# Three transfers of the smallest distances issued by ScalarE, with new stage orders on all engines

### What does this kernel compute?

```python
h = tok(x)                              # decay filter, two projections
h = h + attn0(layernorm(h))             # "f": 16 heads of 16, causal, every fourth key masked
h = h + ffn0(layernorm(h))              # "ff": 1024 hidden, rounded to 8-bit floats
# "g": attention by distance
d2   = maximum(q2[..., :, None] + k2[..., None, :] - 2.0 * qk, 1e-12)
attn = softmax(-sqrt(d2), axis=-1)
h = h + (attn @ v) @ wo.T + bo          # on layernorm(h)
# gated projection, top one of 8 experts, at most 100 tokens each over all sequences
h = h + combine @ (dispatch @ h @ w_expert + b_expert)
```

### What was edited?

The stages `g_near` and `g_nb` of SyncE, which store the transposed smallest distances and load them back, become part of ScalarE's list: ScalarE issues the store right after it has written `near16`, then evicts `g_t2`, then waits for the store and issues the two loads. The waits are the same. All lists but SyncE's have a new order and new lags.

```diff
--- before.py
+++ after.py
@@ -73,35 +73,35 @@
 
 PLAN = {
     "sync": [("tok_x", 0), ("f_m", 1), ("g_q", 2), ("g_k", 2), ("g_ql", 2), ("g_kl", 2), ("g_sq", 2),
-             ("f_q", 0), ("f_k", 0), ("f_ql", 0), ("f_kl", 0), ("g_near", 2), ("g_nb", 2), ("out", 3)],
-    "gpsimd": [("f_x6", 2), ("f_x7", 2), ("g_r", 3), ("f_r", 1), ("f_x0", 1), ("f_x1", 1), ("f_x2", 1),
-               ("f_x3", 1), ("g_p", 2), ("f_x4", 1), ("f_x5", 1)],
-    "scalar": [("g_b5", 3), ("ff_a1", 2), ("g_e0", 3), ("ff_a2", 2), ("g_e1", 3), ("ff_a3", 2), ("g_e2", 3),
-               ("g_e3", 3), ("f_m", 1), ("g_d5", 3), ("g_s", 2), ("g_b6", 3), ("g_b7", 3), ("g_d6", 3),
-               ("f_b0", 1), ("f_b1", 1), ("g_t", 2), ("f_b2", 1), ("tok_s", 0), ("g_v0", 3), ("g_d7", 3),
-               ("f_b3", 1), ("g_q", 2), ("g_sqq", 2), ("g_k", 2), ("g_e4", 3), ("f_b4", 1), ("g_e5", 3),
-               ("g_e6", 3), ("g_e7", 3), ("f_v0", 1), ("g_sq", 2), ("f_b5", 1), ("f_b6", 1), ("tok_h", 0),
-               ("f_b7", 1), ("g_v1", 3), ("g_u", 3), ("f_v1", 1), ("g_b0", 2), ("f_t", 0), ("g_b1", 2),
-               ("g_o", 3), ("f_q", 0), ("g_b2", 2), ("g_d0", 2), ("f_k", 0), ("f_u", 1), ("g_t2", 3), ("g_b3", 2),
-               ("f_o", 1), ("g_m", 2), ("g_near", 2), ("g_b4", 2), ("f_t2", 1), ("route", 3), ("g_d1", 2),
-               ("g_d2", 2), ("g_d3", 2), ("g_d4", 2), ("ff_a0", 1)],
-    "tensor": [("f_a5", 1), ("ff_b", 2), ("g_b6", 3), ("f_m", 1), ("g_v0", 3), ("g_b7", 3), ("f_w", 1),
-               ("f_b0", 1), ("f_b1", 1), ("tok_s", 0), ("g_t", 2), ("f_b2", 1), ("g_q", 2), ("f_b3", 1),
-               ("g_k", 2), ("f_b4", 1), ("f_b5", 1), ("tok_h", 0), ("f_b6", 1), ("f_v0", 1), ("g_sq", 2),
-               ("g_v1", 3), ("f_b7", 1), ("g_w", 2), ("g_n0", 3), ("g_n1", 3), ("g_a0", 2), ("f_v1", 1),
-               ("g_u", 3), ("g_a1", 2), ("g_a2", 2), ("g_o", 3), ("g_a3", 2), ("f_t", 0), ("g_b0", 2),
-               ("f_n0", 1), ("g_b1", 2), ("g_a4", 2), ("f_n1", 1), ("f_q", 0), ("g_b2", 2), ("g_a5", 2),
-               ("f_k", 0), ("f_u", 1), ("g_a6", 2), ("g_t2", 3), ("g_a7", 2), ("f_o", 1), ("g_b3", 2),
-               ("moe0", 3), ("moe1", 3), ("g_near", 2), ("g_b4", 2), ("f_t2", 1), ("f_a0", 0), ("f_a1", 0),
-               ("count", 3), ("ff_a0", 1), ("f_a2", 0), ("g_b5", 2), ("ff_a1", 1), ("f_a3", 0), ("ff_a2", 1),
-               ("ff_a3", 1), ("f_a4", 0)],
-    "vector": [("g_d3", 3), ("f_a4", 1), ("f_a5", 1), ("ff_b", 2), ("g_s", 2), ("g_y", 2), ("f_w", 1),
-               ("g_d4", 3), ("g_d5", 3), ("g_d6", 3), ("g_d7", 3), ("g_q", 2), ("g_k", 2), ("tok_h", 0),
-               ("g_sq", 2), ("f_y", 0), ("g_w", 2), ("g_n0", 3), ("g_n1", 3), ("g_a0", 2), ("g_a1", 2),
-               ("g_a2", 2), ("g_a3", 2), ("g_o", 3), ("g_a4", 2), ("f_n0", 1), ("f_n1", 1), ("g_z", 3),
-               ("f_q", 0), ("g_a5", 2), ("f_k", 0), ("g_a6", 2), ("g_a7", 2), ("f_o", 1), ("g_m", 2), ("moe0", 3),
-               ("f_z", 1), ("moe1", 3), ("route", 3), ("f_a0", 0), ("f_a1", 0), ("count", 3), ("f_a2", 0),
-               ("g_d0", 2), ("f_a3", 0), ("g_d1", 2), ("g_d2", 2)],
+             ("f_q", 0), ("f_k", 0), ("f_ql", 0), ("f_kl", 0), ("out", 3)],
+    "gpsimd": [("f_x3", 1), ("f_x4", 1), ("f_x5", 1), ("f_x6", 1), ("f_x7", 1), ("g_r", 2), ("f_r", 0),
+               ("g_p", 1), ("f_x0", 0), ("f_x1", 0), ("f_x2", 0)],
+    "scalar": [("g_d3", 3), ("ff_a0", 2), ("g_d4", 3), ("g_e0", 3), ("ff_a1", 2), ("g_b5", 3), ("ff_a2", 2),
+               ("ff_a3", 2), ("g_e1", 3), ("g_e2", 3), ("g_e3", 3), ("g_d5", 3), ("g_e4", 3), ("g_s", 2),
+               ("g_b6", 3), ("tok_s", 0), ("g_d6", 3), ("g_t", 2), ("g_b7", 3), ("f_m", 1), ("g_v0", 3),
+               ("g_e5", 3), ("g_q", 2), ("g_sqq", 2), ("g_k", 2), ("g_d7", 3), ("g_e6", 3), ("f_b0", 1),
+               ("f_b1", 1), ("g_e7", 3), ("g_sq", 2), ("tok_h", 0), ("f_b2", 1), ("g_v1", 3), ("f_b3", 1),
+               ("f_b4", 1), ("f_b5", 1), ("f_b6", 1), ("g_u", 3), ("f_b7", 1), ("f_v0", 1), ("g_b0", 2),
+               ("f_v1", 1), ("g_o", 3), ("g_b1", 2), ("f_t", 0), ("g_d0", 2), ("g_d1", 2), ("f_u", 1), ("f_q", 0),
+               ("g_m", 2), ("g_b2", 2), ("g_near", 2), ("g_t2", 3), ("g_nb", 2), ("f_o", 1), ("f_k", 0),
+               ("g_b3", 2), ("g_d2", 2), ("f_t2", 1), ("g_b4", 2), ("route", 3)],
+    "tensor": [("ff_b", 2), ("f_a2", 1), ("f_a3", 1), ("g_v0", 3), ("g_b6", 3), ("tok_s", 0), ("f_a4", 1),
+               ("f_a5", 1), ("g_t", 2), ("g_b7", 3), ("f_m", 1), ("g_q", 2), ("g_k", 2), ("tok_h", 0),
+               ("f_b0", 1), ("f_b1", 1), ("g_w", 2), ("f_b2", 1), ("f_b3", 1), ("g_sq", 2), ("g_v1", 3),
+               ("f_w", 1), ("f_b4", 1), ("g_n0", 3), ("f_b5", 1), ("g_n1", 3), ("g_a0", 2), ("g_a1", 2),
+               ("f_v0", 1), ("g_a2", 2), ("f_b6", 1), ("g_u", 3), ("f_b7", 1), ("g_a3", 2), ("g_o", 3),
+               ("g_b0", 2), ("g_a4", 2), ("f_v1", 1), ("g_a5", 2), ("g_b1", 2), ("f_n0", 1), ("f_n1", 1),
+               ("f_t", 0), ("g_a6", 2), ("g_a7", 2), ("f_u", 1), ("f_q", 0), ("g_b2", 2), ("f_o", 1),
+               ("g_near", 2), ("g_t2", 3), ("f_k", 0), ("g_b3", 2), ("moe0", 3), ("moe1", 3), ("g_b4", 2),
+               ("f_t2", 1), ("g_b5", 2), ("ff_a0", 1), ("count", 3), ("ff_a1", 1), ("ff_a2", 1), ("ff_a3", 1),
+               ("f_a0", 0), ("f_a1", 0)],
+    "vector": [("f_a2", 1), ("g_s", 2), ("f_a3", 1), ("g_y", 2), ("f_a4", 1), ("f_a5", 1), ("g_d5", 3),
+               ("g_d6", 3), ("g_q", 2), ("g_k", 2), ("g_d7", 3), ("tok_h", 0), ("g_sq", 2), ("f_y", 0),
+               ("g_w", 2), ("f_w", 1), ("g_n0", 3), ("g_n1", 3), ("g_a0", 2), ("g_a1", 2), ("g_a2", 2),
+               ("g_a3", 2), ("g_o", 3), ("g_a4", 2), ("g_a5", 2), ("f_n0", 1), ("f_n1", 1), ("g_a6", 2),
+               ("g_a7", 2), ("g_m", 2), ("g_z", 3), ("f_q", 0), ("f_o", 1), ("f_z", 1), ("f_k", 0), ("moe0", 3),
+               ("moe1", 3), ("route", 3), ("g_d0", 2), ("g_d1", 2), ("count", 3), ("g_d2", 2), ("g_d3", 2),
+               ("g_d4", 2), ("f_a0", 0), ("f_a1", 0), ("ff_b", 1)],
 }
 LAST = max(lag for plan in PLAN.values() for _, lag in plan)
 LAG = {eng: dict(plan) for eng, plan in PLAN.items()}
@@ -537,21 +537,6 @@
                     for n, part in enumerate((nh_, nl_)):
                         sp.dma_start(g.Q[ROWM + n:ROWM + n + 1, :, :], part[0:NH, :]).then_inc(g_stack.sem, 16)
                         sp.dma_start(g.K[ROWM + 2 + n:ROWM + 3 + n, :, :], part[32:32 + NH, :]).then_inc(g_stack.sem, 16)
-                if stage == "g_near":
-                    sp.wait_ge(g_n16.sem, g_n16.at(b))
-                    settled(sp)
-                    for part in g_nb:
-                        sp.wait_ge(part.sem, part.before(b))
-                        settled(sp)
-                    sp.dma_start(near_d, near16[:, :]).then_inc(g_nd.sem, 16)
-                if stage == "g_nb":
-                    sp.wait_ge(g_nd.sem, g_nd.at(b))
-                    settled(sp)
-                    sp.wait_ge(g_shift.sem, g_shift.before(b))
-                    settled(sp)
-                    for n in range(2):
-                        sp.dma_start(nearb[:, n * NH // 2:(n + 1) * NH // 2, :],
-                                     bass.AP(near_d.tensor, n * NH // 2 * T, [[0, P], [T, NH // 2], [1, T]])).then_inc(g_nb[n].sem, 16)
                 if stage == "out":
                     sp.wait_ge(m_out.sem, m_out.at(b, 1))
                     settled(sp)
@@ -731,6 +716,20 @@
                     ac.wait_ge(g_nd.sem, g_nd.before(b))
                     await_result(ac, stage, b)
                     ac.activation(near16[:, :], gen.bank(stage)[0:NH, 0:T], ACT.Copy).then_inc(g_n16.sem, 1)
+                    ac.wait_ge(g_n16.sem, g_n16.at(b))
+                    settled(ac)
+                    for part in g_nb:
+                        ac.wait_ge(part.sem, part.before(b))
+                        settled(ac)
+                    ac.dma_start(near_d, near16[:, :]).then_inc(g_nd.sem, 16)
+                if stage == "g_nb":
+                    ac.wait_ge(g_nd.sem, g_nd.at(b))
+                    settled(ac)
+                    ac.wait_ge(g_shift.sem, g_shift.before(b))
+                    settled(ac)
+                    for n in range(2):
+                        ac.dma_start(nearb[:, n * NH // 2:(n + 1) * NH // 2, :],
+                                     bass.AP(near_d.tensor, n * NH // 2 * T, [[0, P], [T, NH // 2], [1, T]])).then_inc(g_nb[n].sem, 16)
                 if stage.startswith("f_b"):
                     n2 = int(stage[3:])
                     slot = 2 * n2 % NPF
```

### What did one profiled run look like?

One profiled execution on the slowest core, in us unless ns is written; L12 is line 12 of the kernel. 1 busy time (PEld: TensorE's weight loads), 2 busy tenths in 40 slices (PEclk: granted clock), 3 DMA queues, 4 the chain that ended last, 5 costly groups with the idle time before them and its releaser, 6 DMA issues.

```text
span 1052.7 us, 23966 instructions
## 1 busy us (share of the span) xinstructions
PE 927.2 (88%) x7913; PEld 729.8 (69%) x7915; DVE 783.7 (74%) x1714; ACT 713.3 (68%) x1249; POOL 248.4 (24%) x600
## 2 busy tenths in 40 slices
PE   8769799999999999999999999999999999887734
PEld 4547587778777777777787777877777777665412
DVE  5244777979697987879797978879797979675642
ACT  1124486778779596867788695968677886857470
POOL 2112213040504032230405041321404050410000
PEclk9899999999999999999999999999999999998965
DMA  3830312323232123223232321232232323201110
GB/s 87 199 43 17 46 51 38 85 31 89 31 77 41 31 72 46 62 31 89 31 89 31 76 43 31 68 47 64 31 89 31 89 32 74 37 3 52 30 50 10
DMA packets 50986, 57.24 MB, mean 54 GB/s; under 512 B 7666, under 2 KB 46604, under 8 KB 50956
## 3 DMA queue, kind: packets, MB, share of 16 engines
q1 hardware_dynamic: 50956, 56.86, 26.3%
HBM read 26.73 MB, written 4.24 MB: 29 GB/s over the span
## 4 chain that ended last, share of the span: by engine, by line
PE 43%; ACT 18%; DVE 18%; issue 17%; DMA 2%; SPq 1%; POOL 0%; DVEq 0%; ACTq 0%; POOLq 0%
PE bank L1032 10%; PE bank L825 7%; PE bank L862 6%; ACT gpr L765 5%; ACT fpr L742 3%; PE bank L1041 3%; PE pair L959 3%; DVE g_ext L1219 3%; PE bank L843 2%; PE pair L947 2%; PE bank L834 2%; ACT gpr L762 2%; DVE g_stats L1124 2%; PE bank L1009 1%; PE pair L941 1%
## 5 line engine op out<-in xcount | busy, mean ns | idle before, releaser
L616 POOL TENSOR_SCALAR_AFFINE_SELECT fpr<-fpr 96x192 f32<-96x192 f32 (+1 forms) x512 | 168.9, 369 | 122.8 <-ACT fpr L742 122.8
L759 ACT ACTIVATE gpr<-pair 128x1004 f32<-128x1004 f32 x128 | 127.4, 1009 | 90.2 <-PE pair L991 87.3
L1231 DVE SCALAR_TENSOR_TENSOR gpr<-gpr,nearb 128x1004 f32<-128x1004 f32 x128 | 158.4, 1279 | 33.9 <-ACT gpr L762 26.3
L1219 DVE TENSOR_REDUCE g_ext<-pair 128x4 f32<-128x1004 f32 x128 | 150.0, 1195 | 15.0 <-PE pair L959 15.0
L765 ACT ACTIVATE gpr<-gpr 128x1004 f32<-128x1004 f32 x128 | 129.5, 1069 | 5.2 <-DVE gpr L1231 5.0
L762 ACT ACTIVATE gpr<-gpr 128x1004 f32<-128x1004 f32 x128 | 128.0, 1038 | 0.0
L1032 PE MATMUL bank<-f_yt,w 128*128 128x251 f32 x512 | 119.9, 384 | 0.0
L627 POOL TENSOR_TENSOR g_hb<-g_h,row_go 128x512 f32<-128x512 f32 x16 | 20.3, 1270 | 396.5 <-DVE res L1304 396.5
L742 ACT ACTIVATE fpr<-pair 96x764 f32<-96x764 f32 x128 | 100.8, 814 | 5.7 <-PE pair L981 5.3
L1032 PEld LDWEIGHTS bank<-f_yt,w 128*128 128x128 f32 x512 | 95.0, 193 | 9.4
L991 PE MATMUL pair<-g_Q,g_K 128*128 128x251 f16 x512 | 77.3, 274 | 7.1 <-ACT gpr L759 5.1
(11 more groups left out here) (206 smaller groups left out, 2010.9 us busy)
## 6 DMA issues: line engine op xcount, KB each, us to landing
nearb<-near_scratch SPq DMA_DIRECT2D x32, 502.0 KB, 5.0
f_Q<-f_qh SPq DMA_DIRECT2D x32, 128.0 KB, 3.4
f_K<-f_kh SPq DMA_DIRECT2D x32, 128.0 KB, 3.8
g_Q<-g_qh SPq DMA_DIRECT2D x32, 128.0 KB, 3.5
g_K<-g_kh SPq DMA_DIRECT2D x32, 128.0 KB, 4.2
xs<-in_x SPq DMA_DIRECT2D x16, 128.0 KB
f_Q<-f_ql SPq DMA_DIRECT2D x16, 128.0 KB, 4.3
f_K<-f_kl SPq DMA_DIRECT2D x16, 128.0 KB, 4.6
```

The costliest lines, as they stand in the source:

```text
L616: ins = po.affine_select(out=t, in_=t, compare_op=ALU.is_ge, fill=0.0, base=base, pattern=[[0, 2], [step_, t.shape[2]]], channel_multiplie ...
L759: ac.activation(slots, sco.bank(stage)[:, :, 0:2 * T], ACT.Ln).then_inc(g_log.sem, 1)
L1219: ve.tensor_reduce(g.ext[:, :, 2 * n2:2 * n2 + 2].rearrange("p k j -> p j k"), sco.bank(stage)[:, :, 0:2 * T].rearrange("p h (k t) -> p h ...
L1231: ve.scalar_tensor_tensor(t, t, CLOSEST, shift[:, None, :].to_broadcast([P, 2, 2 * T]), ALU.max, ALU.subtract).then_inc(g_shift.sem, 1)
```

### How fast was the old version?

| | |
|---|---|
| median time | 1057.5 us |
| time of the profiled execution | 1054.41 us, span 1052.7 us |
| TensorE busy | 927.2 us, 88% |
| VectorE busy | 783.7 us, 74% |
| ScalarE busy | 713.3 us, 68% |
| GpSimd busy | 248.4 us, 24% |
| chain that ended last | TensorE 43%, ScalarE 18%, VectorE 18%, issue 17%, DMA 2% |

### What did the forecast say?

The prediction took TensorE to bound the loop, with dependencies ruling the ends. From 1057.5 us it took 13 for the new orders and added 5 for the issue on ScalarE, giving 1050 us, range 1033 to 1067.

### What happened to the run time?

The edit cost 1.3% of the run time.

The changed kernel takes 1070.7 us (median of four runs, 1070.2 to 1071.5) against 1057.3 us before. The ratio is 1.0129, with a 95% interval of 1.0111 to 1.0146: slower by 1.3%, and outside the predicted range of 1033 to 1067 us.

The account below looks back on a forecast made before the run.

Parts of the forecast that it names:

- TensorE bounds the loop and the rest is dependencies: Loop: TensorE is busy 189.23 of 200 us, idle 10.8; no arithmetic is removed; at the two ends dependencies rule.
- The issue costs 1.2 us of ScalarE per sequence: ScalarE: three DMA issues per sequence, 19 us over sixteen; slack absorbs most, a quarter comes on the path, +5 us.
- New orders win back 1 us of 3.1 us idle per turn: Loop: the new orders recover about 1 us of TensorE's idle time per turn, 13 us over thirteen turns.
- The ends are unchanged: Before and behind the loop: the prediction counted no change in time there.
- The strongest way to the other side: ScalarE's hold and issues delay logarithms and evictions whose buffers TensorE needs: +19 us without recovery, 1076 us; slower given 0.33.

### Why was the prediction wrong?

The kernel is slower for two reasons, one in the loop and one in the fill. A turn is here the time from one sequence's result to the next; it took 58.0 us in the kernel before and usually 58.4 in the changed one. The profiled executions lie 16.8 us apart, the medians 13.4.

**In the loop, ScalarE holds for its own store in front of a norm that TensorE needs, and behind that stands a second limit of the same length.** ScalarE issues the store, evicts one bank, then idles 1.2 us until the store has landed (2.04 us after its issue) and issues two loads (0.84 us) before the logarithm of the first layer's second norm. The variance was there at 549.24 us, the norm starts at 551.43, and TensorE waits 1.4 us in each turn before the transposition behind it. What it waits for last is the bank: the transposition takes over that of the key projection, and both engines read this bank only behind the norm. VectorE had the normalised values at 553.39 us and the bank free at 554.19. With only a quarter of the loads' bytes, the new orders took 1029.9 us, with a turn of 56.5 us and a time ratio of 0.977, when SyncE issued, and 1067.8 us, with a usual turn of 58.4 us and 1.0115, when ScalarE issued: this difference of 38 us is the price of the issue on ScalarE, the hold included. The old orders show it as well, and without leaving bytes out: with the issue alone moved to ScalarE they went from 58.0 to 59.3 us per turn and to 1079.2 us, 2.2% above the kernel before (1055.6 us on the same chip).

**The second limit hid this from the simplest test.** In the new orders the first layer's key projection stands right behind the smallest distances, so its pieces reach the DMA engines together with 1 MB of `nearb`. With all bytes and SyncE issuing, the last piece landed 9.7 us after its issue instead of 4.6, TensorE waited 1.86 us per turn for it, and the time stayed at 1068.5 us. With the loads left on ScalarE but placed behind the key projection in its list it was the same: the wait at the transposition went, the last piece landed 9.9 us after its issue, TensorE waited 1.7 us per turn for it, and the kernel took 1063.9 us. A quarter of the bytes took the second wait away, and the ratio with SyncE issuing went from 1.0109 to 0.9770. Either limit alone holds the usual turn near 58.4 us, above the 58.0 of before; over twelve turns, with two slower ones, that is 7.5 of the 16.8 us between the two profiles.

**In the fill, TensorE waits 4.7 us for the second sequence's input** with two of six stages of the first sequence's maxima still to do, and the matmuls behind it run mostly at 1.2 instead of 2.4 GHz (mean granted clock 0.53 from 40 to 60 us). With that input issued ahead of five loads of weights, the changed kernel took 1063.1 us, a ratio of 1.0071 instead of 1.0129, and the mean clock of that stretch was 0.96. The late input, with the low clock behind it, is therefore about 6 us of the 13.4.

Point by point:

- *TensorE bounds the loop and the rest is dependencies.* Right. It is busy for 379.1 of 400 us before and 375.65 after, with no work added.
- *The issue costs 1.2 us of ScalarE per sequence, and a quarter of it, 5 us in all, comes on the path, since ScalarE has 53 us of slack in 200.* This step failed. In place of 5 us the issue on ScalarE cost 24 us in the old orders and 38 us in the new ones with a quarter of the bytes; in the new orders with all bytes the second limit hid it, and moving the issue back to SyncE won 0.2%, which is within the noise. The size of the issue was right, 0.40 us for one load. But slack is an average; what counted was which stage stood behind the hold. Here that was a norm whose transposition TensorE reaches a few stages later. The hold itself, 1.2 us of standing for the landing, was named and not priced.
- *New orders win back 1 us of 3.1 us idle per turn.* This term of 13 us failed too: the turn became 0.4 to 0.7 us longer, not 1 us shorter. The sign can be right: without the hold and without three quarters of the loads' bytes the turn is 1.5 us shorter than that of before, though the kernel before was not run with fewer bytes, so that the orders' own share of this isn't shown. The gain was booked as a property of the orders, and it depends on where transfers meet. With all bytes nothing of it was measured.
- *The ends are unchanged.* Wrong, and the largest single omission: the first result came 11.2 us later in the profile, 2.8 of them from the first microseconds, and what lies behind the loop was 1.9 us shorter. The new list of TensorE shows the second sequence's filter among the first sequence's maxima, and a look at what SyncE had issued ahead of that input would have found the wait.
- *The strongest way to the other side: ScalarE holding and issuing delays the stages behind it, 1076 us.* That was the mechanism: the logarithm of a norm and the eviction of the key projection, whose bank TensorE needs, came late. The figure lies near that for the old orders (1079.2 us) by luck, since it prices the three issues and not the hold.

The Trainium skill states in "DMA: Bandwidth & Descriptors", section "Issuing engines are not separate DMA queues", that transfers from the scalar, sync and gpsimd engines run on the same 16 DMA engines and interleave, so that issuing from several engines saves only sequencer time. The runs agree: on ScalarE's own queue the 1 MB still stretched the last piece of `f_K` on SyncE's queue, 6.9 us against 4.5 with a quarter of the bytes, and with the loads placed behind the key projection it took 9.9 us, no less than the 9.7 with all of them on one queue. The Trainium skill says on the same page, in the section "Anatomy of one DMA — SWDGE (gpsimd) path", that DMA engines do not wait on semaphores and that such a wait happens on the issuing sequencer before dispatch. The trace agrees for ScalarE: the idle 2.14 us before the norm are this wait, some 1.2 us, and the issue of the loads.

What stays open: whether the new orders with all bytes would keep their 56.5 us per turn if the key projection's pieces were issued ahead of `nearb`. That kernel was not tried. Open too is how much of TensorE's 1.4 us would stay if the transposition took another bank than that of the key projection.

### What carries over to other kernels?

Issue a store that is loaded back from an engine that computes nothing, if there is one: a compute engine that issues both stands still until the store has landed, and the cost is set by the stage behind it in its list, not by its mean slack. When a wait is removed and the time stays, look for the wait that took its place before calling the first one harmless; where there are two limits of the same length, only taking both away shows what either costs. In a software pipeline, check the first turn by itself, with what stands ahead of each early load on its queue.

### What did the runs show of the hardware?

The granted clock of TensorE falls inside the loop as well. Windows of the changed kernel:

```profile
360.00:376.00 16.00, 15.53 (x124) 12.31 (x122) 11.67 (x30) 10.27 (x23) 0.20 (x2) 1.00 0.14 37
376.00:390.00 14.00, 12.16 (x81) 10.24 (x80) 12.88 (x30) 11.34 (x20) 2.16 (x1) 0.88 0.56 120
380.00:383.00 3.00, 3.00 (x13) 2.32 (x12) 2.28 (x8) 1.49 (x3) 0.00 (x0) 0.50 0.74 70
...
670.00:684.00 14.00, 12.51 (x83) 10.64 (x84) 12.88 (x29) 11.34 (x19) 2.16 (x1) 0.88 0.54 116
```

From 380 to 383 us the granted clock was 0.50, which is 1.2 GHz, with TensorE busy all the time; before 379 and from 383 on it was at full. TensorE was busy for 12.16 and 12.51 us of the two stretches of 14. Each such fall cost about 1.4 us: between two writes of `near16` by ScalarE lie 59.8 us around it and 58.4 in a usual turn. The kernel before, the old orders with the issue on ScalarE, and the new orders on SyncE with a quarter of the bytes show 1.00 from 150 to 900 us. In these three no wait of TensorE in the loop is longer than 0.8 us; in the five others, each of which has one to three turns that are longer by some 1.4 us, one wait per turn is 1.4 us or more. In the changed kernel that wait ended at 377.55 us, some 2 us ahead of the fall. It ends like this in every turn and the clock fell in two of twelve, so that the wait alone doesn't settle it.

The start differs between the profiles as well. The window from 9 to 16 us, before and then after:

```profile
9.00:16.00 7.00, 5.46 (x27) 4.44 (x28) 5.37 (x25) 0.59 (x1) 0.00 (x0) 1.00 0.54 152
```

```profile
9.00:16.00 7.00, 5.37 (x18) 4.41 (x19) 4.58 (x24) 0.98 (x2) 0.00 (x0) 0.64 0.64 162
```

The instructions are the same, and the eight matmuls that combine the filter took 2.00 us before and 3.78 us after. `f_h` of the first sequence came 2.8 us later (19.4 against 16.6 us). In the profile of the run with only the weights moved, an edit that acts later, it came at 16.8 us, so the changed lists don't force this loss. But the other four kernels with the new orders had it at 17.8 to 18.3 us, and the old orders with the issue on ScalarE at 16.7. With one profile of each kernel it isn't shown whether the start belongs to the execution or to the program; if to the execution, it would account for most of the 3.4 us by which the two profiles lie further apart than the medians.
